# Five small opening reads of a graph-attention kernel issued on ScalarE's queue instead of SyncE's

### What is the reference?

```python
h = layernorm(x)
# three attention heads over one signed adjacency (3327 x 3327), averaged
hW = h @ W
hp = (node_adj > 0) @ hW
hm = (node_adj < 0) @ hW
e_plus  = leaky_relu(concat([hp, hm]) @ a, 0.2)
e_minus = leaky_relu(concat([hm, hp]) @ a, 0.2)
att = softmax(where(edge_adj > 0, e_plus, where(edge_adj < 0, e_minus, NEG_INF)))
head = att * edge_adj @ hW
# node_adj @ h and the mean of the heads each go through a GRU cell
x = x + de[:, None] * gru(node_adj @ h, h) + dn[:, None] * gru(mean(heads), h)
# mixture of 8 experts, the best 2 of each node
xn = layernorm(layernorm(x)) * gamma + beta
logits = xn @ Wr + br
x = x + sum_of_top2(softmax(top2(logits)) * (gelu(xn @ W1[e] + b1[e]) @ W2[e] + b2[e]))
```

### Which lines change?

The three reads of attention vectors, the read of the router weights and that of gamma leave SP's list and stand at the top of ACT's program, ahead of its first function. The semaphore and what it is waited for are the same. The read of the transposed head weights stays on SP, and x follows it at once.

```diff
@@ -507,12 +507,6 @@
         @block.sync
         def _(sp):
             sp.dma_start(gat_wt_sb, gat_w_t.rearrange("i p f -> p i f")).then_inc(gatw_in, 16)
-            sp.dma_start(w_att[:, SCORES:UC], wr).then_inc(gatw_in, 16)
-            sp.dma_start(gamma_first, gamma.rearrange("(p a) -> p a", a=1), allow_slow_non_contiguous=True)\
-                .then_inc(gatw_in, 16)
-            for i in range(HEADS):
-                sp.dma_start(att_vec[:, i, :], gat_a[i].rearrange("(s p) o -> p (s o)", p=128),
-                             allow_slow_non_contiguous=True).then_inc(gatw_in, 16)
             for k, (t0, t1) in enumerate(((0, 8), (8, TILES))):
                 sp.dma_start(x_nodes[:, t0:t1, :], x[:, t0:t1, :])\
                     .then_inc(x_in[k], 16)
@@ -780,6 +774,12 @@
 
                 nc.scalar.activation(table_out[:, :], zero_bf[:, 0:1], function)
 
+            for i in range(HEADS):
+                act.dma_start(att_vec[:, i, :], gat_a[i].rearrange("(s p) o -> p (s o)", p=128),
+                              allow_slow_non_contiguous=True).then_inc(gatw_in, 16)
+            act.dma_start(w_att[:, SCORES:UC], wr).then_inc(gatw_in, 16)
+            act.dma_start(gamma_first, gamma.rearrange("(p a) -> p a", a=1), allow_slow_non_contiguous=True)\
+                .then_inc(gatw_in, 16)
             root(0)
 
             def keep_turned(first, end):
```

### Where does the old version spend its time?

The page is one execution under the profiler, slowest core; times in us unless marked ns, Lnnn a source line. Parts: engine busy times, 40 slices in busy tenths (PEclk is TensorE's granted clock), DMA queues, the critical chain, the costliest instruction groups (busy, mean ns, idle before and its releaser), DMA issues.

```text
span 938.8 us, 9215 instructions
## 1 busy us (share of the span) xinstructions
PE 886.5 (94%) x2770; PEld 453.5 (48%) x2770; DVE 657.3 (70%) x1218; ACT 643.7 (69%) x848; POOL 151.5 (16%) x167
## 2 busy tenths in 40 slices
PE   5999999999979999999999999999999997699987
PEld 5634344447667444444444444444444443278832
DVE  6534343453388888978999997999999999454225
ACT  2356554531299988878969887897898888169822
POOL 0000000000000000000000800000184040337740
PEclk9999999999989999999999999999999999889989
DMA  8986767503039999889544325211433300377632
GB/s 299 303 290 232 252 222 257 202 2 109 10 103 244 187 207 219 157 185 225 108 76 178 121 104 179 90 50 52 179 121 116 112 18 17 113 215 228 178 128 105
DMA packets 105102, 145.29 MB, mean 155 GB/s; under 512 B 11709, under 2 KB 51447, under 8 KB 104919
## 3 DMA queue, kind: packets, MB, share of 16 engines
q1 hardware_dynamic: 101782, 137.90, 51.9%
q0 software_dynamic: 3264, 6.74, 2.0%
HBM read 122.02 MB, written 22.60 MB: 154 GB/s over the span
## 4 chain that ended last, share of the span: by engine, by line
PE 70%; DVE 13%; ACT 6%; issue 5%; DMA 2%; SPq 2%; POOL 1%; DVEq 0%; ACTq 0%
PE psum L2236 32%; PE psum L1982 16%; DVE big L1488 6%; PE psum L2066 4%; ACT work L930 3%; PE psum L2094 2%; PE psum L2302 2%; DVE work L1478 2%; PE psum L2090 2%; PE psum L2089 2%; PE psum L1965 1%; ACT work L946 1%; POOL y_dram L766 1%; PE psum L1921 1%; PE psum L2378 1%
## 5 line engine op out<-in xcount | busy, mean ns | idle before, releaser
L2236 PE MATMUL psum<-big,h 128*128 128x512 f32 (+1 forms) x1092 | 453.4, 568 | 17.1 <-DVE big L1488 17.1
L1488 DVE TENSOR_TENSOR big<-work,big 128x1536 f32<-128x1536 f32 (+1 forms) x182 | 298.4, 1640 | 46.4 <-PE psum L2236 39.2
L2236 PEld LDWEIGHTS psum<-big,h 128*128 128x128 f32 x1092 | 205.5, 191 | 247.3 <-issue 194.2
L946 ACT ACTIVATE work<-work,shift 128x1536 f32<-128x1536 f32 (+1 forms) x182 | 268.5, 1475 | 19.7 <-DVE work L1478 19.3
L930 ACT ACTIVATE work<-rows,h 128x512 f32<-128x512 f32 x234 | 158.8, 712 | 1.1 <-DVE big L1488 0.8
L1982 PE MATMUL psum<-big,h 128*128 128x512 f32 x312 | 145.8, 610 | 0.0
L719 POOL TENSOR_SCALAR_AFFINE_SELECT big<-big 128x128 f32<-128x128 f32 x50 | 21.9, 437 | 523.7 <-DMA big<-adj_cols_dram 521.3
L1478 DVE TENSOR_SCALAR work<-rows,h 128x512 f32<-128x512 f32 x234 | 106.2, 481 | 0.2
L1982 PEld LDWEIGHTS psum<-big,h 128*128 128x128 f32 x312 | 56.5, 191 | 68.9 <-issue 68.4
L743 POOL DMA_INDIRECT sorted_dram<-rows x44 | 71.3, 1620 | 102.0 <-ACT rows L1013 63.2
L806 ACT ACTIVATE work<-big 128x2048 bf16<-128x2048 f32 (+1 forms) x42 | 74.9, 1784 | 11.3 <-POOLq L732 8.7
(11 more groups left out here) (292 smaller groups left out, 877.6 us busy)
## 6 DMA issues: line engine op xcount, KB each, us to landing
big<-adj_cols_dram SPq DMA_DIRECT2D x30, 2048.0 KB, 7.9
sorted_dram<-zeros SPq DMA_DIRECT2D x15, 910.0 KB, 20.2
big<-adj_cols_dram SPq DMA_DIRECT2D x9, 1024.0 KB, 7.8
big<-adj_cols_dram SPq DMA_DIRECT2D x6, 1536.0 KB, 6.6
rows<-stats_dram SPq DMA_DIRECT2D x12, 768.0 KB, 11.7
h_t<-experts_dram SPq DMA_DIRECT2D x17, 257.5 KB, 3.2
rows<-sorted_dram SPq DMA_DIRECT2D x29, 130.0 KB, 2.9
h<-experts_dram SPq DMA_DIRECT2D x12, 257.5 KB, 3.1
```

What stands on the lines that cost most here:

```text
L946: nc.scalar.activation(place, place, ACT.Exp, bias=shift[:, 0:1], scale=-1.0).then_inc(g_e, 1)
L1488: nc.vector.tensor_tensor(wadj[:, n % 2, :, 0:w], wexp[:, n % SLOTS, :, 0:w], ring[:, place:place + 1, 0:w].broadcast_to([128, HEADS, w]), ...
L2236: done = nc.tensor.matmul(sums[i], h[:, t, 0:H], wadj[:, t % 2 if v == "plain" else 0, i, 0:w], start=t == 0, stop=t == TILES - 1)
```

### How fast was the old version?

| | before |
|---|---|
| time, median of 3 | 940.35 us |
| profiled execution | 940.53 us |
| its span | 938.8 us |
| PE busy | 886.5 us (94%) |
| VectorE busy | 657.3 us (70%) |
| ScalarE busy | 643.7 us (69%) |
| chain that ended last, on PE | 70% |
| chain, on DMA | 2% |

### What happened to the run time?

Slower: a run takes 0.58% more time than it did.

The changed kernel takes 945.21 us (median of 10 runs, 941.74 to 947.22) against 939.98 us for the kernel before (10 runs, 938.16 to 941.07): a ratio of 1.0058, 95% interval 1.0043 to 1.0073. It is slower by 5.2 us (interval 4.0 to 6.9). The profiled span went from 938.8 to 943.4 us, and the mean granted TensorE clock is 0.984 in both.

The account below looks back on a forecast made before the run. The start was taken as bound by reads, with L1921 waiting for x_t. Issuing x and x_t 2.49 us earlier, less the cost of sharing, was to gain about 1.9 us, giving 938.5 us, range 937.5 to 940.8.

Parts of the forecast that it names:

- The small reads: At the start, before w_att: issued on ACT, all landed at about 5.4 us, or 6.7 behind the table load.
- the 7.1 us at which it needed them: Latest landing of the last small read: x_t at 9.8 less 2.7 us from landing to w_att.
- x_t earlier by 2.49 us, less some tenths: Start of L1921: five issues leave SP's queue, so x_t lands near 9.8 instead of 12.28, less some tenths.
- The way to the other side: Small reads land at 11.1, w_att ready at 13.8, L1921 1.4 us later, 941.7 us; chance of slower 0.07.
- The 2.70 us: Before L1921: time from the small reads' landing (L1911 at 5.55) to w_att at 8.25 us.
- x_t at 9.8: Landing of the first part of x_t before L1921, forecast near 9.8 us instead of 12.28.
- A shift at L1921 went on undiminished: From L1921 on TensorE is busy, so the gain moves on undiminished; likeliest 1.5 to 2.3 us.

### Why was the prediction wrong?

The prediction said 938.5 us, at most 940.8, with slower by over 0.2% at a chance of 0.07. The kernel takes 945.21 us against 939.98.

**The main cause.** TensorE's first long work, the product of x_t with the small matrix (L1921), waits for both x_t and the small matrix, which is made from six small reads. The last of these, gamma, landed at 14.3 us; in the kernel before all six had landed when the first product made from them started at 5.55 us. L1921 therefore started at 17.15 us instead of 12.41, and the span grew by 4.6 us. The small reads were late because they now ran beside x and x_t, which SP issued from 1.31 us, on the same DMA engines. With the same five reads on ACT, but x held back until they had landed, gamma took 2.08 us from its issue instead of 11.35, L1921 started at 13.39, and the kernel took 942.14 us.

**The small reads: the step that failed.** The prediction had them all landed at about 5.4 us, or 6.7 if ScalarE's load of its function table went first, and so before the 7.1 us at which it needed them. It took the 2.1 us landing that they had on SP's queue as its term, though it said that they would share the DMA engines with x. That number was read where hardly anything else moved. From 2.9 to 4.5 us of the kernel before SP's queue was the only one with packets, and their bytes round to nothing:

```profile
q1 hardware_dynamic: 716, 0.00, 21.7%
```

Beside x the landing took up to 11.35 us. From 7 to 12 us the two queues moved 319 pieces each, SP's mostly of 6 to 9 KB and ACT's mostly of four bytes. ACT's queue carried 1104 pieces in all, of which 539 were through by 6 us, so its last ones waited behind a long row of large ones. In the half microsecond from 12.5 us, where SP's pieces were 0.7 KB on average, 154 small ones passed instead of some 34. With x and x_t read in shorter pieces gamma landed near 10.2, not 14.3. That the sharing made the small reads late is shown by the run with x held back; that the turns are piece by piece is read from counts, and it holds for only a part of the time.

The Trainium skill, page "DMA: Bandwidth & Descriptors", section "Issuing engines are not separate DMA queues", says that DMAs issued on different engines run on the same 16 DMA engines and interleave; the trace agrees, with 135 packets of each queue from 10 to 12 us. The same page, section "Queues, rings and completion order", says that a DMA engine takes its queues in turn and drains a whole packet, typically of some 9 to 17 descriptors, from one before it switches. The trace agrees that neither queue waits for the other to be empty. Its counts are over all 16 engines and do not settle how many pieces pass in one turn: 319 and 319 from 7 to 12 us fit one each, and 152 of ACT's beside 36 of SP's from 5 to 6 us fit several.

**x_t earlier by 2.49 us, less some tenths: mis-sized.** The first part of x_t was issued 2.48 us earlier, at 2.31, but took 8.9 us to land instead of 7.5 and came 1.1 us earlier, at 11.2. About the same share came of smaller moves: 0.95 us of earlier issue gave L1921 0.52 us when only router weights and gamma were moved. From 4 to 6 us the changed kernel's DMAs moved 265 GB/s, against 411 from 8 to 12. The small pieces on ACT's queue need not be the reason: with only router weights and gamma moved, ACT's queue was empty by then, and the DMAs moved 263 GB/s. Why x begins slowly stays open. By this landing even small reads in time would have brought about 1 us, an estimate, which the time would hardly show.

**The way to the other side: right in kind, too small.** The rival case let the small reads creep between x's large packets, but had them land 1.3 us after x_t, for ScalarE's table load ahead of their issue, with L1921 at 13.8 and 941.7 us. The table load did not come first: it started at 3.68, behind all five issues. The last small read came 3.1 us after the first part of x_t, and x_t itself landed at 11.2 and not 9.8. Its chance was too low: the prediction named the contention and had its mechanism, but gave the landing time from a quiet queue most of the weight.

**What held.** The 2.70 us from the first product of the small reads to the finished matrix was 2.70 again (14.40 to 16.93 + 0.17 = 17.10), so this term of the deadline was right; the other, x_t at 9.8, was not. The five issues moved as planned, x_t from 4.79 to 2.31 us. A shift at L1921 went on undiminished, as forecast for a gain: 4.74 us there, 4.7 at the first product of the heads (261.9 to 266.6 us), 4.6 in the span. VectorE's statistics of x slipped by more, from 8.17 to 17.02 us, since VectorE finishes the small matrix first. They cost nothing: TensorE went on from L1921 to the sums over neighbours without a gap (17.15 + 11.28 = 28.43).

### What carries over to other kernels?

A landing time read off a queue with nothing beside it says little about a read that will share the DMA engines with bulk reads: count its pieces, and the length of the pieces it will take turns with. Reads of many four-byte pieces that an early matmul waits for belong ahead of the bulk in time, not merely on another queue. With router weights and gamma left ahead of x and only the attention vectors moved, they were through in time: x came 1 us later, and ACT's queue had 288 fewer pieces. No placement run here was faster than the kernel before by more than the noise. And an earlier issue of bulk reads is worth what it brings in landings, here 0.4 to 0.6 of it.

### What did the runs show of the hardware that was not expected?

- Two issuing queues shared the DMA engines one packet for one in long stretches: 319 and 319 from 7 to 12 us of the changed kernel, and 67 and 66 in half a microsecond with SP's packets at 2.1 KB. It did not hold in every stretch: the changed kernel moved 36 of SP's and 152 of ACT's from 5 to 6 us, and 45 of SP's (some 9 KB each) and 20 of ACT's from 6 to 7; with shorter pieces it was 147 and 58 from 7 to 8 us. Why stays open. A read of 512 bytes in 128 pieces took 11.3 us beside x, against 2.1 us with x held back.
- The automatic table load stood behind the DMA issues at the top of ACT's program (3.68 us), where it had been ACT's first instruction before (0.80 us).
- Repeated runs of one kernel spread by some 7 us (936.36 to 943.24 for the kernel before, 31 runs) and went with the mean granted TensorE clock: 936.8 us at 0.989, 943.2 us at 0.980. Gains under 0.2% drown in this; starts of L1921 in the traces don't. Among runs with the same mean clock, 0.984, the medians follow these starts within 0.7 us: 941.0 us for the kernel before (12 runs), 945.3 for the changed one (9 runs, L1921 4.74 us later), 942.7 with x held back (6 runs, 0.98 later), 942.5 with shorter pieces (6 runs, 1.40 later), 940.8 with only router weights and gamma moved (8 runs, 0.52 earlier) and 940.05 with only the attention vectors moved (4 runs, 0.87 earlier).
